# Row sums of the attention inverted over four small DMAs instead of transposes, with the chunk loops written out

### Which function is being tuned?

```python
# per layer, x: 2048 x 256, ctx: 1601 x 192
q, k, v = norm(x) @ Wq + bq, ctx @ Wk + bk, ctx @ Wv + bv      # split into heads
att = softmax(q @ k.T / sqrt(dh))                              # per head, 2048 x 1601
x = x + (att @ v) @ Wo + bo
x = x + routed_ffn(norm(x))
```

### What was edited?

Row sums: SyncE writes the rows of sums of a group (four or two rows of 512) from the copied accumulator to a scratch in DRAM and reads them back as 8 rows of 64 per head; VectorE inverts them there in step 4 of the next group; SyncE writes them to a second scratch and reads each head's row back broadcast to the head's partitions; VectorE multiplies in step 7. The transposes, the reciprocal from PSUM and ScalarE's widening stay only for the last group of a layer. The output projection of a chunk moves from steps 6 to 9 to steps 8 to 11. The loops over chunks 1 and 2 are written out on all engines. In the prologue GpSimd normalizes all query chunks at once, into buffers of their own, and TensorE's projections and turns are cut into halves that are put between the max jobs at even distance.

```diff
     slots = [jobs[cut[k]:cut[k + 1]] for k in range(NK)]
-    if not (first and g == 0):
-        slots[2].append(("den", (g - 1) % NG))
-        slots[5].append(("spread", (g - 1) % NG))
-        if g == 0:
-            for i in range(TPQ):
-                slots[6 + i].append(("out", i))
+    if g == 0 and not first:
+        for i in range(TPQ):
+            slots[8 + i].append(("out", i))
     return slots
...
     y_place = nc.dram_tensor("y_place", [PLACES, D], f32, kind="Internal").ap()
+    row_sums = nc.dram_tensor("row_sums", [2, 4, 512], f32, kind="Internal").ap()
+    row_recips = nc.dram_tensor("row_recips", [2, 32, 64], f32, kind="Internal").ap()
     m_parts = nc.dram_tensor("m_parts", [4, NG * TPQ * P], bf16, kind="Internal").ap()
...
             XNC = sb("xn_chunk", [P, TPQ, D], f32, att)
+            XNQ = [XNC[:]] + [PR[d][:].rearrange("p a (b n) -> p (a b) n", n=D) for d in range(1, NQ)]
         ln2 = ExitStack()
         with ln2:
-            sb("skip_sums", [P, 4 * 2 * Q + 2 * Q + 16 + 2 * Q + NG // 2 * Q + Q], f32, ln2)
+            sb("skip_sums", [P, 4 * 2 * Q + 2 * Q + 2 * 64 + 16 + 2 * Q + NG // 2 * Q + Q], f32, ln2)
             sb("skip_keys", [100, 16, S], bf16, ln2)
...
                 sp.dma_start(dst[96:97, :, :], ones_row).then_inc(s_ql[buf], 16)
+            def move_row_sums():
+                g = (os_.n - 1) % NG
+                at = dh - g % 2
+                sp.wait_ge(s_os, os_.at())
+                if ri.n > 0:
+                    sp.wait_ge(s_ri, ri.at())
+                dn.step(16)
+                sp.dma_start(row_sums[g % 2, 0:hpg, :], OS[g % 2][at:P:pw, :]).then_inc(s_dn, 16)
+                sp.wait_ge(s_dn, dn.at())
+                dn.step(16)
+                src = row_sums[g % 2, 0:hpg, :].rearrange("j (b x) -> (j b) x", x=64)
+                sp.dma_start(DEN[g % 2][0:8 * hpg, :], src).then_inc(s_dn, 16)
+            def spread_reciprocals():
+                g = (os_.n - 1) % NG
+                rd.step()
+                sp.wait_ge(s_rd, rd.at())
+                ri.step(16)
+                sp.dma_start(row_recips[g % 2, 0:8 * hpg, :], DEN[g % 2][0:8 * hpg, :]).then_inc(s_ri, 16)
+                sp.wait_ge(s_ri, ri.at())
+                for j in range(hpg):
+                    at = j * pw + g % 2 * dh
+                    src = row_recips[g % 2, 8 * j:8 * j + 8, :].rearrange("b x -> (b x)").partition_broadcast(dh)
+                    sp.dma_start(RDX[g % 2][at:at + dh, :], src).then_inc(s_rx, 16)
...
                             load_queries(L, (it, 3) if g == 0 else (it + 1, g - 1), (g + 3) % 4)
+                        if not (first and g == 0):
+                            os_.step()
+                            move_row_sums()
+                            spread_reciprocals()
                         if not (last and g == NG - 1):
                             store_max_rows(L, (g + 1) % NG)
                 iteration(0, True, False)
-                with sp.Fori(1, NQ - 1) as it:
-                    for c, per in ((mp, 4), (md, 64), (pv, NG * pairs)):
-                        c.loop(it, 1, per)
+                for it in range(1, NQ - 1):
                     iteration(it, False, False)
-                    for c in (mp, md, pv):
-                        c.end(NQ - 2)
                 iteration(NQ - 1, False, True)
                 pv.step(pairs)
+                os_.step()
                 fence(sp, fences)
...
             yd, yf = [Count(q) for q in s_yd], Count(s_yf, YF_FREE)
-            kc, qe, rs, xt, wa = Count(s_kc), Count(s_qe), Count(s_rs), Count(s_xt), Count(s_wa)
+            kc, qe, rs, wa = Count(s_kc), Count(s_qe), Count(s_rs), Count(s_wa)
             kp, qp = Count(s_kp), Count(s_qp)
             staged = Staging({"key": Count(s_kp), "query": Count(s_qp)},
                              {"key": [Count(s) for s in s_kd], "query": [Count(s) for s in s_qd]})
             def normalize_chunk(d):
-                if d > 1:
-                    pool.wait_ge(s_xt, xt.at())
                 for i in range(TPQ):
                     t = d * TPQ + i
-                    last = pool.tensor_scalar(XNC[:, i, :], X[:, t, :], mv[:, t, 0:1], rstd[:, t:t + 1],
+                    last = pool.tensor_scalar(XNQ[d][:, i, :], X[:, t, :], mv[:, t, 0:1], rstd[:, t:t + 1],
                                               ALU.subtract, ALU.mult)
                 last.then_inc(s_xp, 1)
-                xt.step()
...
                 pool.wait_ge(s_rs, rs.at())
-                xt.step()
-                pool.wait_ge(s_xt, xt.at())
-                normalize_chunk(1)
+                for d in range(1, NQ):
+                    normalize_chunk(d)
                 if L == 0:
                     pool.wait_ge(s_kp, kp.at())
                     for u in range(4, 8):
                         split_keys(u, staged.take("key")[0])
                 pool.wait_ge(s_qp, qp.at())
                 for d in range(1, NQ):
-                    if d < NQ - 1:
-                        normalize_chunk(d + 1)
                     split_queries()
                     split_queries()
-                xt.step(NQ)
                 if L < 3:
...
-                def widen_reciprocals(g):
-                    at = g % 2 * dh
-                    rd.step()
-                    act.wait_ge(s_rd, rd.at())
-                    if dv.n > 0:
-                        act.wait_ge(s_ot, dv.at(0))
-                    dv.step()
-                    act.activation(RDX[g % 2][:].rearrange("p (a w) -> p a w", w=pw)[:, :, at:at + dh],
-                                   RD[:, 0:TPQ * hpg].unsqueeze(2).to_broadcast([P, TPQ * hpg, dh]),
-                                   ACT.Copy).then_inc(s_rx, 1)
                 def iteration(first):
                     for g in range(NG):
                         for k in range(NK):
                             exps(k)
                             if k == 0 and not (first and g == 0):
                                 copy_sums((g - 1) % NG)
-                            if k == 3 and not (first and g == 0):
-                                widen_reciprocals((g - 1) % NG)
                 iteration(True)
-                with act.Fori(1, NQ - 1) as it:
-                    n = NG * NK * npair
-                    for c, per in ((sc, n), (pv, n), (o, n), (ot, NG), (rd, NG), (dv, NG)):
-                        c.loop(it, 1, per)
+                for it in range(1, NQ - 1):
                     iteration(False)
-                    for c in (sc, pv, o, ot, rd, dv):
-                        c.end(NQ - 2)
                 iteration(False)
                 copy_sums(NG - 1)
-                widen_reciprocals(NG - 1)
+                wide = RDX[1][:].rearrange("p (a w) -> p a w", w=pw)
+                act.activation(wide[:, :, 0:dh], zero_col[:].unsqueeze(2).to_broadcast([P, TPQ * hpg, dh]), ACT.Copy)
+                rl.step()
+                act.wait_ge(s_rl, rl.at())
+                act.activation(wide[:, :, dh:pw], RD[:, 0:TPQ * hpg].unsqueeze(2).to_broadcast([P, TPQ * hpg, dh]),
+                               ACT.Copy).then_inc(s_rw, 1)
                 act.activation(warm[:], zero_col[:], ACT.Sqrt)
...
                     elif job[0] == "den":
-                        g = job[1]
-                        if rx.n > 0:
-                            dve.wait_ge(s_rx, rx.at(0))
-                        rx.step()
-                        sums = PS[:, bank, :].rearrange("p (a w) -> p a w", w=pw)[:, :, dh - g % 2]
+                        odd = job[1] % 2
+                        sums = PS[:, bank, :].rearrange("p (a w) -> p a w", w=pw)[:, :, dh - odd]
                         dve.reciprocal(RD[:, 0:nd], sums).then_inc(s_sf, 1)
                         dve.wait_ge(s_sf, sf.at())
-                        dve.sem_inc(s_rd, 1)
+                        dve.sem_inc(s_rl, 1)
                     elif job[0] == "spread":
-                        g = job[1]
-                        pair = OT[:, g // 2, :]
-                        into = pair if g % 2 == 0 else OS[1][:]
-                        dve.tensor_tensor(into, OS[g % 2][:], PS[:, bank, :], ALU.mult).then_inc(s_sf, 1)
+                        pair = OT[:, job[1] // 2, :]
+                        dve.tensor_tensor(OS[1][:], OS[1][:], PS[:, bank, :], ALU.mult).then_inc(s_sf, 1)
                         dve.wait_ge(s_sf, sf.at())
-                        if g % 2 == 1:
-                            link(dve.tensor_tensor(pair, pair, OS[1][:], ALU.add))
-                        dve.sem_inc(s_ot, 1)
+                        dve.tensor_tensor(pair, pair, OS[1][:], ALU.add).then_inc(s_ot, 1)
                     else:
                         t = (it - 1) * TPQ + job[1]
                         x = X[:, bass.ds(t, 1), :].rearrange("p a d -> p (a d)") if not isinstance(t, int) else X[:, t, :]
                         dve.tensor_tensor(x, x, PS[:, bank, 0:D], ALU.add).then_inc(s_sf, 1)
+                def invert_row_sums(g):
```

(142 more changed lines are left out.)

### Where does the old version spend its time?

The page is one execution under the profiler, slowest core; times in us unless marked ns, Lnnn a source line. Parts: engine busy times, 40 slices in busy tenths (PEclk is TensorE's granted clock), DMA queues, the critical chain, the costliest instruction groups (busy, mean ns, idle before and its releaser), DMA issues. The chain is left out here.

```text
span 4298.4 us, 58980 instructions
## 1 busy us (share of the span) xinstructions
PE 3824.7 (89%) x18150; PEld 1688.6 (39%) x18151; DVE 2626.8 (61%) x5738; ACT 1957.2 (46%) x2406; POOL 438.1 (10%) x734
## 2 busy tenths in 40 slices
PE   5999999889799999956996699998989999996894
PEld 2333333556423333334664233334532333333562
DVE  4888786545588888723223566663458887874222
ACT  2667677312257767721332244443115776772110
POOL 3300000300310000023002500000220000001102
PEclk8999999899889999967998799998888999996997
DMA  7100000410100000043114100000410000002144
GB/s 131 35 9 13 10 13 2 74 30 20 38 17 13 13 10 13 2 180 115 32 32 93 54 16 13 12 9 20 74 38 17 13 13 10 13 2 76 62 144 110
DMA packets 130576, 170.73 MB, mean 40 GB/s; under 512 B 30724, under 2 KB 112201, under 8 KB 128268
## 3 DMA queue, kind: packets, MB, share of 16 engines
q1 hardware_dynamic: 118412, 126.62, 10.5%
q0 software_dynamic: 11904, 40.88, 4.2%
HBM read 114.51 MB, written 54.66 MB: 39 GB/s over the span
## 5 line engine op out<-in xcount | busy, mean ns | idle before, releaser
L1308 DVE TENSOR_REDUCE mx<-ps 128x1 f32<-128x400 f32 (+1 forms) x3584 | 1811.1, 566 | 505.5 <-PE ps L1862 495.5
L1030 ACT ACTIVATE probs<-ps,zero_col 128x1024 f32<-128x1024 f32 (+1 forms) x1040 | 1113.6, 1111 | 682.1 <-PE ps L1891 682.0
L1862 PE MATMUL ps<-k_stack,q_stack 97*128 97x400 bf16 (+1 forms) x3584 | 1112.4, 347 | 75.4 <-issue 34.8
L1891 PE MATMUL ps<-q_stack,k_stack 100*128 100x512 bf16 (+2 forms) x3328 | 1080.6, 383 | 4.4 <-ACT probs L1030 4.4
L1905 PE MATMUL ps<-probs,v 128*32 128x512 f32 (+2 forms) x5824 | 894.4, 609 | 0.2 <-ACT probs L1030 0.2
L1862 PEld LDWEIGHTS ps<-k_stack,q_stack 97*128 97x128 bf16 x3584 | 295.9, 98 | 1118.6 <-DVE mx L1308 683.3
L1030 ACT ACTIVATE probs<-ps,mask_col 128x1024 f32<-128x1024 f32 (+1 forms) x416 | 441.0, 1111 | 209.3 <-PE ps L1891 209.3
L1891 PEld LDWEIGHTS ps<-q_stack,k_stack 100*128 100x128 bf16 (+2 forms) x3328 | 325.9, 100 | 319.9 <-ACT probs L1030 56.4
L1577 DVE SCALAR_TENSOR_TENSOR x_res<-ps,comb,x_res 128x256 f32<-128x256 f32 x336 | 149.2, 483 | 177.6 <-PE ps L2081 160.1
L1905 PEld LDWEIGHTS ps<-probs,v 128*32 128x32 f32 (+2 forms) x5824 | 140.2, 112 | 244.3 <-issue 233.2
L751 POOL MEMSET wv<- 1x256 f32 x4 | 1.2, 305 | 1824.8 <-DVEq L377 1824.5
(11 more groups left out here) (255 smaller groups left out, 2848.5 us busy)
## 6 DMA issues: line engine op xcount, KB each, us to landing
q_stack<-q_parts SPq DMA_DIRECT2D x384, 64.0 KB, 2.2
q_parts<-qk_part SPq DMA_DIRECT2D x32, 384.0 KB, 2.5
w_up<-in_up SPq DMA_DIRECT2D x17, 704.0 KB, 4.3
x_place<-zeros POOLq DMA_DIRECT2D x2, 5120.0 KB, 31.5
k_stack<-k_parts SPq DMA_DIRECT2D x48, 200.1 KB, 12.1
k_stack<-k_parts POOLq DMA_DIRECT2D x48, 200.1 KB, 16.6
k_parts<-qk_part SPq DMA_DIRECT2D x24, 384.0 KB, 2.9
w_all<-in_up SPq DMA_DIRECT2D x5, 1024.0 KB, 20.6
```

The costliest lines, as they stand in the source:

```text
L1030: act.activation(PR[pair[0] % 4][0:r, :, :], PS[0:r, 2 * b:2 * b + 2, :], ACT.Exp, bias=mask_col[0:r, k:k + 1] if L == 3 else zero_col[0:r ...
L1308: ins = dve.reduce_max(MX4[g % 2][:, u, c:c + 1], PS[:, bank, 0:CK[c]], AX.X)
L1862: last = mm(PS[:, bank, 0:CK[c]], QS[g][0:97, slot_of(j), qt * P:(qt + 1) * P], KS[0:97, (g * hpg + j) * nsub, CKO[c]:CKO[c] + CK[c]], sta ...
L1891: last = mm(PS[0:r, b + i, :], KS[0:rows, (g * hpg + jj) * nsub + sub, k * P:k * P + r], QS[g][0:rows, slot_of(jj) + sub, :], start=sub == ...
```

### What were the times without the change?

| | us |
|---|---|
| median of three executions | 4297.04 (4295.97 to 4303.7) |
| the profiled execution | 4300.1, its span 4298.4 |
| TensorE (PE) busy | 3824.7 (89%) |
| VectorE (DVE) busy | 2626.8 (61%) |
| ScalarE (ACT) busy | 1957.2 (46%) |
| GpSimd (POOL) busy | 438.1 (10%) |

### Faster or slower?

The kernel now needs 2.6% less time.

| | before | after |
|---|---|---|
| median | 4296.51 us (4291.99 to 4303.7) | 4186.2 us (4183.45 to 4188.72) |
| ratio | | 0.9742, 95% interval 0.9725 to 0.9758 |
| span of the profiled execution | 4298.4 us | 4187.0 us |
| TensorE busy | 3824.7 us | 3716.8 us |
| VectorE busy | 2626.8 us | 2640.9 us |

What follows compares the result with a forecast made beforehand. TensorE was taken to bound the attentions, with VectorE next. Transposes 78 us, loops about 12 and prologue 5 made 95 us of gain, less about 5 for VectorE, giving 4207 us, range 4165 to 4265 us.

Steps and rivals of the forecast that it cites:

- main term: Attentions of four layers: taking both sets of four transposes from 60 of 64 groups gains 78 us.
- TensorE is the limit there: Attentions: TensorE busy 207.9 of 210 us, so work taken from it shortens the kernel almost one for one.
- The transposes are worth 78 us: Attentions: both sets of transposes show 1.29 us a group in layer 1; four layers give 78 us.
- VectorE would be felt more, 5 us back: VectorE's share rises and its late slots are felt more, taking about 5 us from the gain.
- VectorE's exchanged operations about as long as before: Attention groups: the operations VectorE exchanges for the row sums take about as long as the old ones.
- The loops are worth 12 us: Attention loops: writing them out removes the one 2.9 us issue gap layer 1 shows, about 12 us in four layers.
- The even prologue is worth 5 us: Prologues: even spacing feeds VectorE better but makes the last query parts later; 5 us of gain in sum.
- The risk that the prediction named: Prologues of layers 1 to 3: last query parts come later, and the first row of maxima isn't stored before them.
- The chain of four DMAs fits: Each group: DMAs of 2.2 to 2.5 us take some 5 us before steps 4 and 7, where 9 us are left.
- The way in which the time would have risen: Slow transfers stop VectorE at both steps, then TensorE: 2 us a group, about 4322 us; chance of slower 0.06.

### Why was the prediction right, and where its terms were off?

The forecast was 4207 us; the kernel takes 4186.2, a gain of 110 where about 90 had been expected. The main cause of the outcome is that TensorE, the limit in the four attentions, has less to do there: the row sums no longer pass through eight transposes in 60 of the 64 groups. With the transposes put back and all else of the change kept, the kernel took 4252.2 us, and the attentions were 66.9 us longer. With equally long transposes of a constant, which wait for nobody, added to the changed kernel, the attentions grew by 74.4 us. So the time is TensorE's own, and not that of a chain of waits.

The mechanism of the main term was right; that the total came as near as 20 us is partly luck. The row sums brought less than forecast and the stretches outside cost 5.6 us more, and this hid a part of what the loops and, above all, the prologue brought beyond their terms.

**TensorE is the limit there: right.** It was busy for 98 to 100% of the stretches read in the attentions before and after, and VectorE rose only to 90%.

**The transposes are worth 78 us: somewhat too large.** Those that wait for nobody cost 74.4 us, with a turn of a PSUM bank and a reduction of 0.16 us on VectorE for each set, which were not separated from them. The old ones put back cost 66.9 us; what VectorE takes back (below) agrees with the difference. The term had been taken from busy time: four transposes at 0.65 us. But the next matmul starts while the last transpose still shows as running. In the kernel before, layer 0 first and then layer 2 (start, length):

```profile
470.81 0.66 PE L1871 MATMUL ps<-ident,recip_wide 128*128 128x128 f32 x4
471.39 1.06 PE L1905 MATMUL ps<-probs,v 128*32 128x512 f32 x8
...
2552.05 0.60 PE L1871 MATMUL ps<-ident,recip_wide 128*128 128x128 f32 x4
2552.58 1.08 PE L1905 MATMUL ps<-probs,v 128*64 128x512 f32 x4
```

From start to next start a set takes 0.58 us, in layer 2 0.53 us: 2 x (45 x 0.58 + 15 x 0.53) = 68 us. The Trainium skill, "Perfetto Trace Analysis", Identifying the Most-Contended Engine, warns that matmul busy time is a poor measure of how close a kernel is to its roofline, because matmuls are pipelined. Here busy time read a seventh more than start to start. That 68 lies so near to 66.9 is in part chance: against the kernel with the transposes put back TensorE waited 8 us more for VectorE, and its score and max matmuls together took about 11 us less from start to next start. Why they did was not isolated.

**VectorE would be felt more, 5 us back: right in kind, about 8 us.** In the four attentions TensorE's waits for VectorE sum to 13.3 us with the transposes put back, and to 21.3 us after the change. The line of them that grew, in layer 0, with the transposes put back and then after the change (us in total, times, longest):

```profile
PE ps L1848 <- DVE mx L1293: 0.7, 3, 0.2
```

```profile
PE ps L1892 <- DVE mx L1323: 3.5, 6, 0.6
```

The six waits stand where VectorE multiplies and adds in one go, in step 7 of every second group, and TensorE's next max job has to wait for it (after the change, layer 0; start, length):

```profile
219.00 0.68 DVE L1365 TENSOR_TENSOR o_sum<-o_sum,recip_wide 128x512 f32<-128x512 f32 x1
219.72 0.69 DVE L1366 TENSOR_TENSOR o_t<-o_t,o_sum 128x512 f32<-128x512 f32 x1
...
220.95 0.34 PE L1892 MATMUL ps<-k_stack,q_stack 97*128 97x400 bf16 x1 [0.58 <-DVE mx L1323]
```

With the constant's transposes added the waits stayed at 21.3 us, which agrees with the 7.5 us between 74.4 and 66.9. The forecast had also called VectorE's exchanged operations about as long as before. The multiplication is (0.68 us), but the reciprocal of 32 x 64 elements takes 0.53 us where that of 128 x 16 took 0.25.

**The loops are worth 12 us: too small.** With the loops alone written out the kernel took 4283.2 us against 4300.7, 17.6 us less, and its attentions 19.7 us less. The forecast took one idle gap of TensorE at the back edge, 2.9 us, for each layer; the gaps were 3.7, 2.9 and 2.5 us in layers 0, 1 and 3, and none in layer 2. It left out that TensorE then ran on at its lower clock: in layer 0 the granted clock was 0.50 for 10 us, pairs of score matmuls took 1.06 us instead of 0.59, and the back edge cost 8.3 us in all. For the gap itself the Trainium skill, "Runtime: NRT & Kernel Launch", Instruction fetch mechanics, offers a cause: a taken branch out of the pages at hand must fetch its target first. The trace agrees: from 440 to 449.2 us, the stretch with the gap, the kernel before moved six packets on the queues for instructions, and the kernel with the loops written out none (packets, MB, share of 16 engines' time):

```profile
q8 instruction: 2, 0.03, 1.9%
q14 instruction: 4, 0.03, 1.2%
```

**The even prologue is worth 5 us: the largest miss.** It brought 27 to 28 us. With the old prologue alone put back the kernel took 4218.4 us, and its four prologues 235.3 instead of 208.3 us. The prologue is VectorE's: 88 row maxima at about 0.5 us each. The question is how long VectorE stands beside that, and this had not been read. Before, in layer 1 (start, length, in brackets the idle time before it):

```profile
1157.19 1.54 DVE L1308 TENSOR_REDUCE mx<-ps 128x1 f32<-128x400 f32 x3 [2.04 <-PE ps L1862]
...
1166.21 1.54 DVE L1308 TENSOR_REDUCE mx<-ps 128x1 f32<-128x400 f32 x3 [0.70 <-PE ps L1862]
1172.89 1.54 DVE L1308 TENSOR_REDUCE mx<-ps 128x1 f32<-128x400 f32 x3 [5.15 <-PE ps L1862]
1177.06 1.54 DVE L1308 TENSOR_REDUCE mx<-ps 128x1 f32<-128x401 f32 x3 [2.64 <-PE ps L1862]
```

and TensorE in the same stretch:

```profile
1170.55 1.97 PE L1919 MATMUL ps<-ident,xn_chunk 128*128 128x128 f32 x8 [4.04 <-POOL xn_chunk L739]
```

After the change, in the same layer:

```profile
1128.45 2.02 DVE L1323 TENSOR_REDUCE mx<-ps 128x1 f32<-128x401 f32 x4 [0.15 <-PE ps L1892]
1130.76 26.08 DVE L1323 TENSOR_REDUCE mx<-ps 128x1 f32<-128x401 f32 x52 [0.28 <-PE ps L1892]
```

Before, as long as projections came between the max jobs, VectorE ran dry after nearly every third of them, by 0.7 to 2.0 us, and by 5.15 and 2.64 us where TensorE waited 4.04 us for GpSimd to fill the one buffer again; from 1172 to 1177 us, behind that stop, the granted clock was 0.59. After, 52 maxima follow each other without a break; VectorE's waits for the max jobs in this prologue fell from 20.5 to 8.5 us (5.2 and 5.3 of them ahead of its first maximum), and the prologue from 62.4 to 53.4 us. The same by stretch, layer 1, before (with its later part, in which TensorE had only max jobs) and then after:

```profile
1150.40:1212.80 62.40, 53.08 (x142) 19.25 (x143) 45.74 (x96) 7.38 (x12) 41.44 (x48) 0.66 0.20 63
1179.00:1212.00 33.00, 28.55 (x66) 6.65 (x65) 31.30 (x68) 0.69 (x1) 16.84 (x23) 0.56 0.15 48
```

```profile
1123.30:1176.70 53.40, 44.25 (x142) 16.45 (x143) 48.59 (x96) 7.40 (x13) 27.66 (x34) 0.82 0.22 73
```

TensorE's granted clock rose from 0.66 to 0.82, and TensorE did the same 142 matmuls in 44 instead of 53 us. Most of that is not a gain of its own: the lower clock before lay mainly in the later part, where VectorE was busy for 31.3 of 33 us at a clock of 0.56. With the separate buffers alone the prologues of layers 1 and 3 took 55.6 and 55.8 us, with the even order alone 54.9 and 55.1, with both 53.4 and 54.2, with neither 62.7 and 63.0: either of them removes the 4 us stop. The risk that the prediction named, the later query parts holding up the first row of maxima, is there and small: TensorE waited 1.6 us for it in layer 1.

**The rest of the kernel had no term: 5.6 us longer.** These are the stretches outside prologues and attentions; 4.6 us of them lie in the feed-forward of layer 0 and the projections behind it, which the change does not touch. That stretch took 387.8 us before and 391 to 396 us in the seven other kernels of this study, also where only the loops were written out. What differs is TensorE's clock: in the first 97.4 us of it before and the 102.0 us that answer to them after, the same 308 matmuls took 81.0 and 85.9 us at a granted clock of 0.84 and 0.80. Why less was granted was not isolated.

**The chain of four DMAs fits: right.** VectorE waited for it only in a layer's last group, where it has nothing else to do, and by 1.1 us at most elsewhere, in a few groups of layers 0, 2 and 3. The reciprocals landed some 3 us ahead of their use, and 0.6 us at the least outside the last groups. The way in which the time would have risen, late transfers that stop VectorE in steps 4 and 7, did not come about: steps of about 3 us leave room for transfers of 1.7 to 1.8 us.

### What carries over to other kernels?

When work is taken from the engine that is the limit, size it from the start of the first instruction to the start of the one after it, not by its busy time, and then look at the next engine: here two of its operations behind each other made the shortened engine wait 0.6 us. When a change reorders a stretch, find the engine that bounds that very stretch (here VectorE, in a prologue that the page's averages hide) and add up its idle gaps: that sum is the most that the order can give. And where TensorE is the limit, count a stop of it twice, once for the gap and once for the lower clock behind it; a small loop around long straight code can cost more at its back edge than its gap shows.

### What did the runs show of the hardware?

**The pauses of TensorE at the loop's back edge were followed by the lower clock.** After the idle 3.67 us in layer 0 the granted clock was 0.50 (1.2 GHz) from 449 to 459 us and 1.00 (2.4 GHz) from 460 us on: pairs of 512-column bf16 matmuls took 1.06 us, and 0.59 to 0.60 us at the full clock; the written-out kernel shows 0.59 us throughout. Pauses of 2.9 and 2.5 us in layers 1 and 3 had the clock at 0.50 for 7 and 10 us behind them. The Trainium skill, "TensorE: Matmul & The Clock Gate", Why this matters for your kernels, advises against idle gaps of TensorE between its bursts in the middle of a kernel. This trace agrees: these three pauses, with the clock behind them, cost 8.3, 5.8 and 7.0 us.

**Short VectorE operations became over four times as long beside GpSimd.** In layer 1's prologue after the change the split of the row maxima fell together with GpSimd's split of the queries (start, length; VectorE, then GpSimd):

```profile
1157.54 0.28 DVE L1330 TENSOR_SCALAR m_neg<-ps 16x128 f32<-16x128 f32 x1 [0.44 <-PE ps L1895]
...
1158.23 1.27 DVE L1333 TENSOR_TENSOR m_rest<-m_neg,m_part 16x128 f32<-16x128 f32 x1
...
1160.14 1.26 DVE L1335 TENSOR_TENSOR m_part<-m_rest,m_part 16x128 bf16<-16x128 f32 x1
```

```profile
1158.20 1.16 POOL L789 TENSOR_TENSOR qk<-qk,qk_part 128x512 f32<-128x512 f32 x1
1159.42 0.61 POOL L790 CAST qk_part<-qk 128x512 bf16<-128x512 f32 x1
1160.12 1.15 POOL L791 TENSOR_TENSOR qk_part<-qk,qk_part 128x512 bf16<-128x512 f32 x1
```

The operations with two inputs in SBUF on 16 x 128 elements took 1.27 and 1.26 us where they took 0.28 us in the kernel before, with GpSimd idle. Each began 0.02 to 0.03 us behind an operation of GpSimd and ended 0.1 us after it. The Trainium skill, "SBUF — State Buffer", Who interferes with whom, states that an operation of VectorE with two SBUF inputs contends with one of GpSimd that reads SBUF, and that their shared port pair is an exclusive lock; this trace agrees, with 1.27 against 0.28 us. It cost some 2.5 us of the new prologue, which VectorE bounds.
